# Graph attention in one pass of four lanes with a running maximum, in place of two passes

## The diff under test

The attention layer becomes one pass. The edges are cut into 176 groups of 256, with all destinations of a group in one window of 64 nodes. Four lanes each take 44 groups in order; a batch is one group of every lane, 8 tiles. Per batch the source rows are gathered once, `RING_A` = 24 slots deep. The scores of the four lanes stand in partitions 32 apart in one PSUM bank, as plain fp32 products of a single relu part. A forward and a backward scan give each edge the running maximum of its destination within the batch, carried from batch to batch; the weights are the exponentials against it. The window's sums `cur` are multiplied by `exp(old maximum - new maximum)` where a destination continues, or by zero where the window changes, and the new sums are added. SyncE's DMA queue then copies each lane's `cur` into its window's slot of `acc`. Seams between lanes are merged at the end, and rows are moved by DMA from window order to node order. The second layer uses the same tables, and its gather ring grows from 16 to 24 tiles. Preparation of the tables is rewritten to match.

```diff
-TPG = 4
-GE = TPG * P
-NG = NC - 1 + NT - 1
...
+WD = 64
+CE = 2 * P
+NC = (E + CE - 1) // CE
+NG = NC + NW - 1
+T = 2 * NG
+LANES = 4
+NB = NG // LANES
+BT = 2 * LANES
+HB = H // 2
+SB = D // 2
+SW = SB + HB
+RW = 2 * SW + 2 * HB
+RING_A = 3 * BT
+RING = 24
...
+            def keep_windows(i):
+                sp.wait_ge(S["cur_done"], i + 1)
+                for j in range(LANES):
+                    w = sp.value_load(slot_i[0:1, NB * j + i:NB * j + i + 1], min_val=0, max_val=NW + LANES - 2)
+                    sp.dma_start(acc[:, bass.ds(w, 1), :], cur[:, j, :].unsqueeze(1)).then_inc(slot_done[i % 2], 16)
+            for i in range(NB):
+                if i >= 2:
+                    sp.wait_ge(S["x_ready"], i - 1)
+                for j in range(LANES):
+                    sp.dma_start(pen[32 * j:32 * j + H, i % 2, 0:CE],
+                                 pen_tab[NB * j + i, :].partition_broadcast(H)).then_inc(pen_in[i % 2], 16)
+                if i >= 3:
+                    keep_windows(i - 3)
+            for i in range(NB - 3, NB):
+                keep_windows(i)
...
+            for i in range(NB):
+                for u in range(BT):
+                    if i >= 3:
+                        pool.wait_ge(S["sum_done"], BT * (i - 3) + u + 1)
+                        pool.sem_inc(S["gate"], 1)
+                    g.indirect_dma_start(
+                        out=gat[:, ring_of(i, u), :], out_offset=None, in_=xl_tab[:, :],
+                        in_offset=bass.IndirectOffsetOnAxis(ap=src_idx[:, tile_of(i, u):tile_of(i, u) + 1], axis=0),
+                    ).then_inc(gath[ring_of(i, u)], 16)
...
+            def transposed_onehot(i, hf):
+                act.wait_ge(S["ot_p"], 2 * i + hf + 1)
+                need(act, S["z_ready"], BT * (i - 1))
+                a.copy(ot[:, i % 2, hf * D:(hf + 1) * D], ps[:, MISC, :]).then_inc(S["ot_ready"], 1)
+            def stage_rows(i, j):
+                w = act.value_load(win_i[0:1, NB * j + i:NB * j + i + 1], min_val=0, max_val=NW - 1)
+                if i:
+                    act.wait_ge(S["z_ready"], BT * (i - 1) + 2 * j + 2)
+                a.copy(xr_now[:, j, :].unsqueeze(1), xr_tab[:, bass.ds(w, 1), :].bitcast(F32)).then_inc(S["xr_staged"], 1)
+            def leaky(i, n):
+                act.wait_ge(S["z_ready"], BT * i + n + 1)
+                need(act, S["sc_done"], i)
+                cp = n % 2
+                a.activation(zr[:, n // 2, 2 * cp:2 * cp + 2, :].rearrange("p c e -> p (c e)"), ps[:, (BT * i + n) % 3, :],
+                             ACT.Relu).then_inc(S["zr_done"], 1)
+            def weights(i):
+                act.wait_ge(S["x_ready"], i + 1)
+                a.activation(wex[:], wex[:], ACT.Exp).then_inc(S["exp_done"], 1)
+            def weights_by_edge(i):
+                act.wait_ge(S["ex_p"], i + 1)
+                for k in range(2):
+                    m = a.copy(weight_columns(i).rearrange("p (j k) b h -> p j k b h", j=LANES)[:, :, k],
+                               ps[:, MISC, k * P:(k + 1) * P].rearrange("p (j q) -> p j q", j=LANES)[:, :, 0:H].rearrange("p j (b h) -> p j b h", b=2))
+                m.then_inc(S["ex_ready"], 1)
+            def rescale(i):
+                act.wait_ge(S["f_p"], i)
+                act.wait_ge(S["cur_done"], i)
+                a.activation(fac_e[:].rearrange("p j h -> p (j h)"), ps[:, 7, FAC_AT:FAC_AT + LANES * HB],
+                             ACT.Exp).then_inc(S["f_ready"], 1)
...
+            for i in range(NB):
+                go, ahead = i + 1 < NB, i + 2 < NB
+                if go:
+                    leaky(i + 1, 0)
+                    leaky(i + 1, 1)
+                weights(i)
+                if ahead:
+                    transposed_onehot(i + 2, 0)
+                if go:
+                    leaky(i + 1, 2)
+                    leaky(i + 1, 3)
+                if ahead:
+                    stage_rows(i + 2, 0)
+                if go:
+                    leaky(i + 1, 4)
+                    leaky(i + 1, 5)
+                if ahead:
+                    transposed_onehot(i + 2, 1)
+                    stage_rows(i + 2, 1)
+                if go:
+                    leaky(i + 1, 6)
+                    leaky(i + 1, 7)
+                weights_by_edge(i)
+                if i:
+                    rescale(i)
+                if ahead:
+                    stage_rows(i + 2, 2)
+                    stage_rows(i + 2, 3)
...
+            def build_onehot(i):
+                need(dve, S["sum_done"], BT * (i - 3))
+                d = drel[:].rearrange("p (j i k) -> p j i k", j=LANES, k=2)[:, :, i, :]
+                v.tensor_tensor(onehot[:, i % 4].rearrange("p (j k) d -> p j k d", j=LANES),
+                                iota2[:].unsqueeze(1).unsqueeze(1).broadcast_to([P, LANES, 2, 2 * WD]),
+                                d.unsqueeze(3).broadcast_to([P, LANES, 2, 2 * WD]), ALU.is_equal).then_inc(S["o_ready"], 1)
+            def running_max(i):
+                s = i % 2
+                dve.wait_ge(S["sc_done"], i + 1)
+                dve.wait_ge(pen_in[s], 64 * (i // 2 + 1))
+                before = fwd[:, 1 - s, CE - 1:CE]
+                link(v.tensor_tensor_scan(fwd[:, s, :], pen[:, s, 0:CE], ps[:, MISC, 0:CE], before if i else -BIG,
                                           ALU.add, ALU.max))
...
+                link(v.tensor_tensor_scan(top[:, ::-1], pen[:, s, 1:CE + 1][:, ::-1], fwd[:, s, ::-1], -BIG, ALU.add, ALU.max))
+                need(dve, S["ex_p"], i)
+                v.tensor_tensor(wex[:], ps[:, MISC, 0:CE], top[:], ALU.subtract).then_inc(S["x_ready"], 1)
+                if i == 0:
+                    v.tensor_copy(tiny[:, 0:1], top[:, 0:1])
+                    return
+                v.scalar_tensor_tensor(tiny[:, 0:1], top[:, 0:1], still_lane[:, i:i + 1], tiny[:, 0:1], ALU.add, ALU.max)
+                link(v.tensor_tensor(tiny[:, 1:2], before, top[:, 0:1], ALU.subtract))
+                need(dve, S["f_p"], i - 1)
+                v.tensor_scalar(dlt[:], lane_head[:, 0, :], tiny[:, 1:2], None, ALU.mult)
+                v.tensor_scalar(ind[:], lane_ind[:], d1_lane[:, i:i + 1], None, ALU.is_equal).then_inc(S["d_ready"], 1)
+            def weigh_rows(i):
+                dve.wait_ge(S["ex_ready"], i + 1)
+                for u in range(BT):
+                    row = gat[:, ring_of(i, u), 0:2 * SW].rearrange("p (b c) -> p b c", b=2)
+                    r = row[:, :, 0:SB].rearrange("p b (h c) -> p b h c", c=C)
+                    v.tensor_tensor(r, r, row[:, :, SB:SW].unsqueeze(3).broadcast_to([P, 2, HB, C]), ALU.mult).then_inc(S["w_done"], 1)
+            def add_windows(i):
+                sums = ps[:, 4:8, 0:SW]
+                if i == 0:
+                    dve.wait_ge(S["sum_done"], BT)
+                    v.tensor_copy(cur[:], sums).then_inc(S["cur_done"], 1)
+                    return
+                dve.wait_ge(S["f_ready"], i)
+                link(v.tensor_tensor(fac[:], fac_e[:], same_all[:, i::NB].unsqueeze(2).broadcast_to([P, LANES, HB]), ALU.mult))
+                dve.wait_ge(slot_done[(i - 1) % 2], 16 * LANES * ((i - 1) // 2 + 1))
+                dve.wait_ge(S["cur_done"], i)
+                by_head = cur[:, :, 0:SB].rearrange("p j (h c) -> p j h c", c=C)
+                v.tensor_tensor(cur[:, :, SB:SW], cur[:, :, SB:SW], fac[:], ALU.mult)
+                link(v.tensor_tensor(by_head, by_head, fac[:].unsqueeze(3).broadcast_to([P, LANES, HB, C]), ALU.mult))
+                dve.wait_ge(S["sum_done"], BT * (i + 1))
+                v.tensor_tensor(cur[:], cur[:], sums, ALU.add).then_inc(S["cur_done"], 1)
...
+            for i in range(3):
+                build_onehot(i)
+            running_max(0)
+            for i in range(NB):
+                weigh_rows(i)
+                if i + 1 < NB:
+                    running_max(i + 1)
+                if i + 3 < NB:
...
+                add_windows(i)
...
+            def onehot_T(i, hf):
+                pe.wait_ge(S["o_ready"], i + 1)
+                need(pe, S["ot_ready"], 2 * i + hf)
+                need(pe, S["x_ready"], i - 1)
+                for q in range(BT // 2):
+                    m = tm.matmul(ps[:, MISC, q * P:(q + 1) * P].bitcast(FR), onehot[:, i % 4, hf * BT // 2 + q, :], ident_r[:],
+                                  start=True, stop=True, is_transpose=True)
+                m.then_inc(S["ot_p"], 1)
+            def sums_of_rows(i, j):
+                for cp in range(2):
+                    n = BT * i + 2 * j + cp
+                    need(pe, S["zr_done"], n - 2)
+                    for c2 in range(2):
+                        for k in range(2):
+                            if cp == 0 and c2 == 0:
+                                pe.wait_ge(gath[ring_of(i, 2 * j + k)], gath_count(i))
+                            tm.matmul(ps[:, n % 3, c2 * CE + k * P:c2 * CE + (k + 1) * P].bitcast(FR),
```

(141 more changed lines are left out.)

1216 lines of the change are left out of this document (492 added, 724 removed).

## The computation

```python
xl = (x @ Wl).reshape(-1, HEADS, C)
xr = (x @ Wr).reshape(-1, HEADS, C)
h = jax.nn.leaky_relu(xl[src] + xr[dst], NEG_SLOPE)
e = jnp.einsum('ehc,hc->eh', h, att)
m = jax.ops.segment_max(e, dst, num_segments=N_NODES)
ex = jnp.exp(e - m[dst])
denom = jax.ops.segment_sum(ex, dst, num_segments=N_NODES)
alpha = ex / (denom[dst] + 1e-16)
msg = alpha[..., None] * xl[src]
out = jax.ops.segment_sum(msg, dst, num_segments=N_NODES)
return out.reshape(-1, HEADS * C) + gat_bias
```

## Baseline

| | |
|---|---|
| time, median of 3 runs | 2355.96 us (2354.02 to 2366.55) |
| profiled execution: its time / span | 2369.91 / 2368.2 us |
| TensorE (PE) busy | 1922.9 us, 81% |
| its weight loads (PEld) | 1104.8 us, 47% |
| VectorE (DVE) busy | 1296.0 us, 55% |
| ScalarE (ACT) busy | 722.1 us, 30% |
| GpSimd (POOL) busy | 1132.0 us, 48% |
| DMA | 338.89 MB, mean 143 GB/s |

### Profiler output for the unedited kernel

The page is one execution under the profiler, slowest core; times in us unless marked ns, Lnnn a source line. Parts: engine busy times, 40 slices in busy tenths (PEclk is TensorE's granted clock), DMA queues, the critical chain, the costliest instruction groups (busy, mean ns, idle before and its releaser), DMA issues.

```text
span 2368.2 us, 32402 instructions
## 1 busy us (share of the span) xinstructions
PE 1922.9 (81%) x8570; PEld 1104.8 (47%) x8570; DVE 1296.0 (55%) x2587; ACT 722.1 (30%) x1473; POOL 1132.0 (48%) x1187
## 2 busy tenths in 40 slices
PE   5888888888955777788777799995788887878996
PEld 2455655665633444444444344463444444444543
DVE  5756665666667555566555500034666666666114
ACT  1344554554530000000000311022555555555232
POOL 1377676676636666666665000005656555654000
PEclk9999999998986888888888899997989899899998
DMA  8166666665643666666665000036766666664001
GB/s 292 49 172 184 176 178 171 175 181 158 176 116 99 197 170 193 165 197 184 187 171 157 0 0 0 1 84 174 215 189 194 196 189 189 182 181 136 1 0 44
DMA packets 151655, 338.89 MB, mean 143 GB/s; under 512 B 68501, under 2 KB 71266, under 8 KB 150606
## 3 DMA queue, kind: packets, MB, share of 16 engines
q0 software_dynamic: 85184, 281.55, 42.9%
q1 hardware_dynamic: 65766, 54.25, 7.7%
q10 hardware_dynamic: 615, 2.05, 0.4%
HBM read 324.16 MB, written 21.54 MB: 146 GB/s over the span
## 4 chain that ended last, share of the span: by engine, by line
PE 59%; issue 12%; DVE 9%; another core or an unknown queue 8%; POOL 3%; ACT 3%; DMA 3%; DVEq 2%; SPq 0%; POOLq 0%; ACTq 0%
PE ps L1446 12%; PE ps L1507 8%; PE ps L1517 7%; PE ps L1487 6%; PE ps L1476 6%; PE ps L1371 4%; PE ps L1568 3%; PE ps L1554 3%; PE ps L1497 2%; DVE gat_c L1074 2%; PE ps L1380 2%; PE ps L1447 2%; PE ps L1361 2%; POOL gat_a L466 2%
## 5 line engine op out<-in xcount | busy, mean ns | idle before, releaser
L504 POOL DMA_INDIRECT rows<-x_tab,src x352 | 340.0, 966 | 534.4 <-DMA x_tab<-vrow 310.3
L1446 PE MATMUL ps<-gat_c,onehot 128*128 128x512 f32 x704 | 431.2, 707 | 124.2 <-DVE gat_c L1074 116.1
L484 POOL DMA_INDIRECT gat_c<-xl_tab,idx_stage x352 | 379.0, 1077 | 246.3 <-issue 100.6
L466 POOL DMA_INDIRECT gat_a<-xl_tab,idx_stage x352 | 362.9, 1031 | 153.3 <-issue 98.5
L960 DVE SCALAR_TENSOR_TENSOR zr_lo<-ps,zr_hi 128x512 fp32r<-128x512 f32 x352 | 237.7, 687 | 204.5 <-issue 113.4
L1181 DVE TENSOR_TENSOR rows<-rows,ps 128x512 f32<-128x512 f32 x352 | 240.8, 685 | 194.1 <-PE ps L1507 96.5
L1517 PE MATMUL ps<-rows,onehot 128*64 128x256 f32 x1408 | 224.6, 430 | 107.5 <-ACT rows L653 66.1
L588 ACT ACTIVATE zr_hi<-ps 128x512 fp32r<-128x512 f32 x352 | 201.8, 599 | 241.7 <-PE ps L1371 207.0
L653 ACT ACTIVATE rows<-rows 128x512 f32<-128x512 f32 x352 | 222.3, 632 | 63.0 <-DVE rows L1181 46.1
L1447 PEld LDWEIGHTS ps<-e_all,onehot 128*128 128x128 f32 x704 | 147.1, 209 | 195.7 <-issue 195.7
L1074 DVE TENSOR_TENSOR gat_c<-gat_c,e_all 128x512 f32<-128x512 f32 x352 | 233.9, 688 | 2.3 <-POOL acc L493 2.3
(11 more groups left out here) (274 smaller groups left out, 2484.7 us busy)
## 6 DMA issues: line engine op xcount, KB each, us to landing
ea_g<-ea_pad SPq DMA_DIRECT2D x176, 64.0 KB
ea_pad<-in_edge_attr_dram SPq DMA_DIRECT2D x1, 10000.0 KB, 35.3
gat_a<-xl_tab,idx_stage POOLq DMA_INDIRECT x352
gat_c<-xl_tab,idx_stage POOLq DMA_INDIRECT x352
rows<-x_tab,src POOLq DMA_INDIRECT x352
W_sb<-in_L_gnn_W_dram SPq DMA_DIRECT2D x4, 1024.0 KB
W_sb<-in_L_gnn_W_dram SPq DMA_DIRECT2D x16, 256.0 KB
e_scr<-est SPq DMA_DIRECT2D x88, 32.0 KB
```

Of the source, the lines that this page charges most:

```text
L466: g.indirect_dma_start(out=gat_a[:, k, :].bitcast(F32), out_offset=None, in_=xl_tab[:, :], in_offset=bass.IndirectOffsetOnAxis(ap=idx_stag ...
L484: g.indirect_dma_start(out=gat_c[:, k, :], out_offset=None, in_=xl_tab[:, :], in_offset=bass.IndirectOffsetOnAxis(ap=idx_stage[:, k:k + 1] ...
L504: g.indirect_dma_start(out=rows2[:, t % RING, :], out_offset=None, in_=x2_tab[:, :], in_offset=bass.IndirectOffsetOnAxis(ap=src2[:, t:t + ...
L1446: tm.matmul(o[:, 0:D], onehot[:, h, k, :].bitcast(F32), gat_c[:, u, 0:D], start=(k == 0), stop=(k == TPG - 1))
```

## Measured

New time over old: 0.912, so faster.

The kernel with the change takes 2159.95 us (median; 2152.13 to 2168.34). In runs on the same chips the kernel before took 2365.68 us (2354.02 to 2382.87). The ratio is 0.912, with a 95% interval of 0.910 to 0.915: about 206 us faster. The forecast was 2008 us, with a range of 1925 to 2110.

The account below looks back on a forecast made before the run. The attention was taken as bound by each batch's chain across TensorE, ScalarE and VectorE: 44 x 18 = 792 us, plus 15 and 25, is 832 instead of 1180 us, saving 348 of 2356: 2008 us, range 1925 to 2110.

Parts of the forecast that it names:

- a batch's sum, 18 us: One attention batch's recurring chain: rows 9.5 us, weights' transposes about 2, weighing 5.5, last sum 0.6; 17.6, 18 with semaphores.
- The rows on TensorE: Attention batch: 40 transposes and 16 destination-row products, about 8 us; ScalarE beside them some 7.5; 9.5 us allowed.
- the weights' transposes: Attention batch, after the rows: transposes of the weights and their copies, estimated at about 2 us.
- the weighing of rows on VectorE: Attention batch: eight tiles at 0.69 us, 5.5 us, then the last sum by 0.6 us; scores lie under the chain.
- The overlap of the scores: Attention scores on TensorE: column groups assumed to overlap as in the second layer, 704 pairs in 224.6 us.
- The fixed terms: Around the attention's 44 batches: 15 us to fill, plus 25 us for lane seams and the extra move of rows behind.
- the saving of 348 us: Attention stretch: one pass of 832 us in place of two passes and the maxima between, 1180 us.
- SyncE's copies: Attention batches: the copies have a whole batch to land, so they were given little weight; no size stated.
- The rival in which everything runs in series: Attention: the lanes' scores and sums don't overlap on TensorE; 28 us a batch, 1272 us, hence 2450 us; chance of slower 0.04.

## Afterwards

### Why the prediction was right in direction and too hopeful in size

**The main cause of the gain.** One pass, 47 us of fill and then 44 batches 20.2 us apart, takes 921 us where two passes and the maxima between them took 1183 us. Each source row is gathered once instead of twice, and no score goes to DRAM and back; no run takes these parts one by one. That saves 261 us; 39 us of it go back behind the pass and about 12 us elsewhere. The forecast named this cause, and its direction was right: 2160 us against 2356 (2366 in all the runs).

**The main cause of the shortfall.** The forecast put a batch at 18 us; it took 20.2. While GpSimd issues the eight indirect gathers of a batch, ScalarE's waits for TensorE end late (53 of 234 leaky activations, the relu of each product, by over 0.5 us, the longest by 3.9 us), and TensorE, which waits for ScalarE, stands idle; then its clock is at 1.2 GHz when the scores come. Without the gathers after the third batch a period took 14.8 instead of 20.3 us, every wait of ScalarE whose end the profile cannot name was gone (75 us in 600 with the change), and the granted clock rose from 0.82 to 0.99. With as many bytes loaded by SyncE's queue these waits were gone as well, at the same DMA share of 0.47, and a period took 17.3 us, with 2.2 us of waits for those loads in it. So 5.5 us of each batch hang on the gathers, and the late starts on their being GpSimd's indirect gathers and not on the bytes; whether their issue or their transfer does it is open.

**How the 5.5 us are made up.** Between 200 and 800 us a batch took, on average, 12.4 us from its first row transpose to its first score and 8.2 us from there to the last sum. Without the gathers it was 8.7 and 6.2 us. The first part, 3.7 us less, is mostly the gaps: in the chain of waits from 200 to 1000 us, 16.2% ends at an unnamed release, 0.162 x 20.3 = 3.3 us a batch. The second, 2.1 us less, goes with the clock: scores, linear part and sums took 3.62, 1.00 and 3.89 us, and without the gathers, mostly at the full clock, 2.05, 0.64 and 3.73 us.

**The step that failed: a batch's sum, 18 us, with only engine times in it.** The late starts had no term. Yet the kernel before showed them: in its second pass VectorE waited 123 us in such waits for TensorE's sums, and 10.2% of the chain through its attention, about 120 us, ended so.
- The rows on TensorE were put at 8 us and allowed 9.5, the weights' transposes at 2, together 11.5. Measured: 12.4 us with the gaps, 8.7 without gathers. The work took less than allowed; that this term missed by only 0.9 us is luck, since time allowed for the pace of two engines went to gaps that the sum did not know.
- The scores were said to hide under the weighing of rows on VectorE, which with the last sum was put at 6.1 us. They do run beside each other (scores from 602.0, weighing from 601.98). But then TensorE is the longer: scores, linear part and all sums stand in a row on it, 8.5 us in that batch and 8.2 on average. Without the gathers they took 6.2 us, just what was allowed for. So leaving the scores out would have cost nothing at the full clock, though not because they hide; the lower clock made it an error of 2.1 us. With three quarters of the scores left out the period fell by 2.2 us.
- The overlap of the scores was taken from the second layer's sums as "704 pairs in 224.6 us". The trace counts 1408 because each plain fp32 product is recorded as two instructions; there were 704 products, 352 pairs, 0.64 us a pair. The Trainium skill, "FP8 and Floating Point Precision", section "TensorE Precision Notes", says that full fp32 takes several passes; the doubled records agree in direction, and no run here counts the passes.

**The fixed terms.** The fill was 47 us instead of 15: the first gathers are issued from 121 to 151 us, 24 in a row, and ScalarE has gaps of 5.0, 8.5 and 5.7 us in that time. With SyncE's loads in place of the gathers the first weighing came at 151.8 instead of 171.9 us. Behind the pass the forecast added 25 us and the trace shows 39 more than before (58.2 against 19.4). The largest piece, 16.1 us, is VectorE's wait for rows that go from window order to node order by DMA; it idles another 7.3 us before it merges the seams:

```profile
1069.82 13.54 SPq L355 DMA_DIRECT2D rows<-nrm  x8
...
1086.68 4.29 DVE L1079 TENSOR_TENSOR rows<-rows,x_sb 128x512 f32<-128x512 f32 x5 [16.10 <-DMA rows<-nrm]
```

**The sum of the misses,** between the profiled executions: 43 periods x 2.2 = 94 us; the fill 32; the end of the pass 12 less (the 44th batch is a tail of 6.5 us, not 18); the move behind it 14; the second layer and the ends 12; the two passes before had been 1183, not 1180, us, 3 less. That is 137 us, the saving of 348 us less the 211 that the spans show. The rest of the 152 us between the medians is the kernel before, slower by 10 us in the later runs, and the spread.

**What was said rightly.** SyncE's copies got little weight: with all but the last two batches' left out the period fell by 0.3 us and the time stayed at 2158 us. The rival in which everything runs in series, 28 us a batch, lay 8 us off. That rival put the loss in the wrong place: TensorE's column groups do overlap (32 score instructions of 0.62 us each take 3.64 us), and what the sum lacked is time in which TensorE had nothing to do.

**What was refuted on the way.** Late delivery of instructions: with 32 more of them per batch on ScalarE the period stayed at 20.3 us. A cure by timing: with each batch's gathers started beside the scores, the period fell only to 19.1 us, since issuing eight takes 11.4 us and reaches into the next rows. What stays open is which part is late while GpSimd issues, TensorE's products themselves (their recorded ends are modelled) or only the signal of them. All such gaps named here stand before an instruction that waits for TensorE, on ScalarE and VectorE alike, and no run tells the two apart.

### What to carry to other kernels

A sum of engine times is the floor of a period; before it is called the period, look in the trace of the kernel before for idle time that ends at nothing the profile names (here VectorE had 123 us of it before its additions in the second pass, and ScalarE 83 us in front of one group of the second layer; both ran beside GpSimd's gathers). When a stage's engines hand work to and fro every microsecond, ask what GpSimd issues at that time, and count a gap twice: once as idle time, and once as the lower clock on the products behind it.

### What the runs showed of the hardware that was not expected

- While GpSimd issues indirect gathers (about 1.3 us apart), instructions of ScalarE and VectorE that wait for TensorE start late, by up to 3.9 us with the change, 5.9 us with the gathers moved and 9.1 us in the kernel before. With the change, all 53 late activations between 200 and 800 us start within 1.8 us of the end of a gather's issue, 32 of them while the next gather is being issued. With as many bytes loaded by SyncE's queue there was none. The Trainium skill, "DMA: Bandwidth & Descriptors", section "SWDGE vs HWDGE vs iDMA", says that GpSimd writes the descriptors of such gathers into rings in SBUF, where VectorE can lock it out, and that DMAs issued from SyncE or ScalarE never touch that path. That is interference with GpSimd, and no run here shows it; what the runs show is the other direction, waits for TensorE that end late.
- The four lanes' scores, 32 instructions, took 1.93 us at a granted clock of 1.00 and 3.64 us at 0.50 after a stretch (616 to 621 us) in which TensorE worked 0.84 us; the sums behind them took 3.73 us at the full clock and 4.1 us in a window whose mean was 0.89.
